# Short products that only occupy TensorE, added in the constant load, the norms and one add stage, and mostly taken out of the routers of 32 experts

## The chip, the cores and the metric

The kernel runs on one core of a Trainium2 chip. The metric is the device time of one execution in microseconds; three executions of the kernel before took 2727.85, 2704.53 and 2710.92 us, median 2710.92. TensorE (PE) runs at one of two granted clocks, 1.2 or 2.4 GHz. The profile shows it as PEclk, a share of full speed: 0.5 is 1.2 GHz, 1.00 is 2.4 GHz, and a value between them says how much of a stretch was spent at each.

## The reference, cut to what matters

An activation x of 2 x 1024 tokens with 128 features runs through six blocks, each with its own layer norm and a residual:

```
x = x + 0.5 * moe8(layernorm(x))            # softmax router, 2 of 8 experts, one shared   "f1"
x = x + causal_attention(layernorm(x))      # 16 heads of 8                                "a1"
x = x + 0.5 * moe8(layernorm(x))            #                                              "f2"
x = x + 0.5 * window_block(layernorm(x))    # rmsnorm, windowed attention, projection,
                                            # rmsnorm, router 4 of 32, 32 experts          "g1"
x = x + encoder(layernorm(x))               # attention, norm, two linear maps, norm       "b1"
x = x + 0.5 * window_block(layernorm(x))    #                                              "g2"

layernorm(x) = (x - mean) / sqrt(var + eps)
router of 32: glogits = h2 @ gate_w + gate_b; topv, topi = top_k(glogits, 4); gw = softmax(topv)
```

## The kernel before, in words

Everything is held transposed: 128 features on the partitions and 2048 tokens (T) along the free axis, cut into NCH = 4 chunks of 512 tokens (NC) or NT = 16 tiles of 128. The work is a sequence of phases. Each phase is a block with one hand-written program for each engine, ordered by semaphores; all engines meet at its end before the next phase begins (line 47 in the trace is this meeting). Tiles are named by the phase's tag: f1n_mean is the tile `mean` of the norm of block f1, g1o the second norm of g1, g1r its router, g1e its experts, b1j the last norm of the encoder. The add stage of the encoder (tag b1k) shows only as the one line 1929.

`load_constants` (line 90) issues eight DMAs on SP's queue and clears two tiles on POOL, zero_bf first. TensorE has no program in it.

`feature_norm` (line 111) stands ten times in the trace: eight centred ones (f1n, a1n, f2n, g1n, b1n, b1f, b1j, g2n) and two without centring (g1o, g2o). Sums over the 128 features are products with mean_w, a 128 x 128 tile filled with 1/128. For each chunk: `average` (TensorE, line 169) makes the mean in PSUM; `centre` (DVE, line 246) subtracts it; `squares` (ACT, line 216); `powers` (TensorE, line 179) sums the squares with four products whose moving operand is a single column; `deviations` (ACT, line 220) takes a square root, `inverse` (DVE, line 251) the reciprocal; `lay` (DVE for even chunks, POOL for odd ones, line 147) spreads it on a diagonal; `widen` (TensorE, line 185) makes of it a 128 x 512 tile in `spread`; `scale` (DVE, line 267 or 270) multiplies. TensorE's order is average(0), average(1), powers(0), average(2), powers(1), average(3), powers(2), widen(0), powers(3), widen(1) to widen(3); without centring the averages are left out and it begins with powers(0). g1n and g2n have `second`, a further stretch that makes a doubly normed copy for the window block (lines 208 and 261). A product of f32 operands shows as two LDWEIGHTS and two MATMUL instructions.

`router` (line 368) makes logits by 16 products, then DVE does the selection in many small steps counted by the semaphore `vec`; each completed step adds one. For 32 experts step 1 is the biased logits (line 460), steps 2 to 17 the sixteen MAX8, 18 to 33 the sixteen index searches, 34 the cast, 35 the copy of the largest, 36 `hit` (line 485), 37 line 487, 38 the first combine (line 488), 39 the total, 40 the reciprocal (line 494), 41 the scaling; then line 497 finishes `combine`. Meanwhile TensorE waits for given steps and runs `keep_busy`, products of mean_w and the identity into a PSUM tile `idle` that nobody reads. TensorE is in order: the 16 transposes of `combine` (line 417) stand behind them, four ACT copies (line 437) and a store on SP's queue (line 518) behind the transposes. Fourteen more such products follow the transposes, beside the copies and the store.

`experts` (line 522) is the long stage behind each router and begins with products of zeros that clear its sums. `add_to` (line 1921) is one DVE instruction that adds the encoder's result to x; TensorE has no program in it, and block g2 begins behind it.

Of the kernel before, what the change touches and what calls it, by code (L numbers as in the profile page):

```python
# [23 lines left out]
NCH = T // NC  # L24
# [5 lines left out]
def chunk(n, width=NC):  # L30
    return slice(n * width, (n + 1) * width)
# [58 lines left out]
def load_constants(nc, dram, sbuf):  # L90

    with Phase(nc, "load") as p:
        loaded = p.sem("loaded")
        zeroed = p.sem("zeroed")
        block = p.block()

        @block.sync
        def _(sp):
            for name in sbuf:
                if name in dram:  # L100
                    sp.dma_start(sbuf[name][:], dram[name]).then_inc(loaded, 16)
            sp.wait_ge(loaded, 16 * sum(name in dram for name in sbuf))

        @block.gpsimd
        def _(pool):
            pool.memset(sbuf["zero_bf"][:], 0.0).then_inc(zeroed, 1)
            pool.memset(sbuf["mean_w"][:], 1.0 / D).then_inc(zeroed, 1)
            pool.wait_ge(zeroed, 2)


def feature_norm(nc, tag, sbuf, src, dst, eps, center=True, weight=None, second=None,
# [3 lines left out]
    with Phase(nc, tag) as p:  # L115
        mean = [p.ps(f"mean{s}") for s in range(2)] if center else None
        power = [p.ps(f"power{s}", [128, NT // NCH]) for s in range(2)]
        spread = [p.ps(f"spread{n}") for n in range(NCH)]
# [17 lines left out]
        block = p.block()  # L136
        x = dst if center else src
        per_chunk = NC // 128

        @block.sync  # L140
        def _(sp):
            if early is not None:
                early.load(sp)
# [19 lines left out]

        @block.tensor
        def _(pe):
            def average(n):
                if n >= 2:
                    pe.wait_ge(centered, n - 1)
                pe.matmul(mean[n % 2][:], sbuf["mean_w"][:], src[:, chunk(n)], start=True,
                          stop=True).then_inc(mean_done, 1)  # L170

            def powers(n):
                pe.wait_ge(squared, n + 1)
                if n >= 2:
                    pe.wait_ge(dev_done, n - 1)
                    if second is not None:
                        pe.wait_ge(column, n - 1)
                for t in range(per_chunk):
                    mm = pe.matmul(power[n % 2][:, t:t + 1], square[:, chunk(n * per_chunk + t, 128)],
                                   sbuf["mean_w"][:, 0:1], start=True, stop=True)  # L180
                mm.then_inc(power_done, 1)

            def widen(n):
                pe.wait_ge(diagonals[n % 2], n // 2 + 1)
                pe.matmul(spread[n][:], sbuf["mean_w"][:], diagonal[:, chunk(n)], start=True,
                          stop=True).then_inc(spread_done, 1)

            if center:
                average(0)
                average(1)  # L190
            powers(0)
            if center:
                average(2)
            powers(1)
            if center:
                average(3)
            powers(2)
            widen(0)
            powers(3)
            for n in range(1, NCH):  # L200
                widen(n)
            for n in range(NCH if second is not None else 0):
                pe.wait_ge(diagonals2[n % 2], n // 2 + 1)
                if n >= 2:
                    pe.wait_ge(scaled, n - 1)
                else:
                    pe.wait_ge(centered, NCH)
                pe.matmul(spread2[n][:], sbuf["mean_w"][:], diagonal2[:, chunk(n)], start=True,
                          stop=True).then_inc(spread2_done, 1)
# [158 lines left out]
def router(nc, tag, sbuf, h, parts, gate, bias, combine_dram, E, K, softmax_first):  # L368
# [6 lines left out]
    with Phase(nc, tag) as p:  # L375
        logits = p.ps("logits", [128, NT, E])
        turned = [p.ps(f"turned{n}") for n in range(NCH)]
        idle = p.ps("idle", [128, 128])
# [12 lines left out]
        block = p.block()  # L391
# [7 lines left out]
        @block.tensor  # L399
        def _(pe):  # L400
            for t in range(NT):
                mm = pe.matmul(logits[:, t, :], h[:, chunk(t, 128)], gate[:, 0:E], start=True, stop=True)
            mm.then_inc(logits_done, 1)

            def keep_busy(products):

                for _ in range(products):
                    pe.matmul(idle[:], sbuf["mean_w"][:], sbuf["ident"][:], start=True, stop=True)

            for steps_done, products in ([(1, 8), (5, 6), (21, 11), (37, 3), (40, 3)] if softmax_first else  # L410
                                         [(1, 8), (17, 11), (33, 3), (34, 5), (35, 3), (36, 3), (37, 3),
                                          (40, 3)]):
                pe.wait_ge(vec, steps_done)
                keep_busy(products)
            pe.wait_ge(combine_done, 1)
            for t in range(NT):
                mm = pe.transpose(turned[t // 4][0:E, chunk(t % 4, 128)], combine[:, t, :],
                                  sbuf["ident"][:])
                if t % 4 == 3:
                    mm.then_inc(turned_done, 1)  # L420
            keep_busy(14)
# [645 lines left out]
def project(nc, tag, pieces, early, name, resid, out, load=False):  # L1067


    count = len(pieces)  # L1070
    with Phase(nc, tag) as p:
        acc = [p.ps(f"acc{n}") for n in range(NCH)]
        w, b = early[name + "_w"], early[name + "_b"]
        acc_done, added = p.sem("acc_done"), p.sem("added")
        block = p.block()

        @block.sync
        def _(sp):
            if load:
                early.load(sp)  # L1080

        @block.tensor
        def _(pe):
            early.wait(pe)
            for n in range(NCH):
                for c in range(count):
                    mm = pe.matmul(acc[n][:], w[:, c, :], pieces[c][:, chunk(n)], start=(c == 0),
                                   stop=(c == count - 1))
                mm.then_inc(acc_done, 1)

        @block.vector
        def _(dve):
            early.wait(dve)
            for n in range(NCH):
                dve.wait_ge(acc_done, n + 1)
                dve.scalar_tensor_tensor(out=out[:, chunk(n)], in0=acc[n][:], scalar=b[:, 0:1],
                                         in1=resid[:, chunk(n)], op0=ALU.add,
                                         op1=ALU.add).then_inc(added, 1)
            dve.wait_ge(added, NCH)
# [818 lines left out]
                last.then_inc(group_copied, 1)  # L1918


def add_to(nc, tag, x, y):

    with Phase(nc, tag) as p:
        added = p.sem("added")
        block = p.block()

        @block.vector
        def _(dve):
            dve.tensor_tensor(x[:], x[:], y[:], ALU.add).then_inc(added, 1)
            dve.wait_ge(added, 1)  # L1930


def encoder_block(nc, tag, sbuf, dram, x, h):

    with Phase(nc, tag) as outer:
        u = outer.sb("u", [128, T])
        early = Early(outer, dram, "enc_qkv_w", "enc_qkv_b", "enc_o_w", "enc_o_b", "enc_1_w", "enc_1_b",
                      "enc_2_w", "enc_2_b")
        feature_norm(nc, tag + "n", sbuf, x, u, EPS, early=early)
        with Phase(nc, tag + "a") as p:  # L1940
            narrow = Narrow(p, dram, positions_split=True)
            qkv_in_parts(nc, tag + "q", dram, narrow, u, early, "enc_qkv", h)
            with Phase(nc, tag + "c") as inner:
                v_true = inner.sb("v_true", [128, B, 8, 128])
                turn_values(nc, tag + "d", sbuf, dram, narrow, v_true)
                relative_bias(nc, tag + "e", sbuf, dram, narrow, v_true, h)
            narrow_attention(nc, tag + "x", sbuf, dram, narrow, causal=False)
        collect_heads(nc, tag + "y", dram, h, True, dram["bias_out"])
        project(nc, tag + "z", [h], early, "enc_o", u, u)
        feature_norm(nc, tag + "f", sbuf, u, u, 0.0)  # L1950
        transform(nc, tag + "h", u, early, "enc_1", h)
        project(nc, tag + "i", [h], early, "enc_2", u, u)
        feature_norm(nc, tag + "j", sbuf, u, u, 0.0)
        add_to(nc, tag + "k", x, u)


def mixture(nc, tag, sbuf, dram, x, h):
# [140 lines left out]
```

## Time and profile before

| | |
|---|---|
| median of the runs, us | 2710.92 (2704.53 to 2727.85) |
| the profiled execution, us | 2714.88 |
| its span from first to last instruction, us | 2713.1 |
| mean granted clock of TensorE | 0.94 |
| busy: PE, DVE, ACT, POOL | 90%, 75%, 53%, 30% |

The span is what the rows cover; the execution's own time is 1.8 us more. The table says that TensorE is the busiest engine and that it ran below full clock for some part of the time. Busy shares are means over stages with different limits, so the rows below go by stage.

### The profile page before, as it was taken

What the parts mean: (1) busy time and instruction counts of PE and PEld (TensorE: products, weight loads), DVE (VectorE), ACT (ScalarE), POOL (GpSimd) and SP (SyncE); (2) the same over time, 40 slices, a digit from 0 to 9 for tenths busy, and PEclk for the clock granted to TensorE, in tenths of its full rate; (3) what the DMA queues carried; (4) which work ended last, traced back from release to release, by engine and by line L of the source; (5) the groups of instructions that cost most, each with busy time, mean ns of one, the idle gap of its engine ahead of it and who ended that gap; (6) DMA issues with size and microseconds to landing.
All of it is one profiled execution on the core that took longest, in us unless ns stands there. A gap on an engine that the chain in (4) does not pass through costs nothing. (4 is left out here: it accounts for less than half of the span.)

```text
span 2713.1 us, 38962 instructions
## 1 busy us (share of the span) xinstructions
PE 2445.2 (90%) x12420; PEld 1467.3 (54%) x12420; DVE 2036.8 (75%) x4038; ACT 1424.8 (53%) x3042; POOL 820.0 (30%) x799
## 2 busy tenths in 40 slices
PE   8995999869988999899996599999669899999998
PEld 6773333247756555488884422222136555467887
DVE  5984877439978999278886288888248899638887
ACT  3553455625521787246665047676521487626665
POOL 3544222215536000046665100000005300016665
PEclk9997899979999999899998789999888999989999
DMA  2213111022212000034442601010222000004443
GB/s 89 83 39 91 32 45 42 6 62 88 79 43 47 1 1 1 11 120 159 148 149 63 165 21 39 22 39 5 43 51 47 5 1 1 9 26 159 154 147 123
DMA packets 104852, 166.68 MB, mean 61 GB/s; under 512 B 55170, under 2 KB 77570, under 8 KB 92850
## 3 DMA queue, kind: packets, MB, share of 16 engines
q1 hardware_dynamic: 87812, 162.77, 19.0%
q10 hardware_dynamic: 16896, 2.10, 0.5%
q8 instruction: 77, 1.26, 0.2%
q14 instruction: 67, 0.55, 0.1%
HBM read 145.36 MB, written 12.78 MB: 58 GB/s over the span
## 5 line engine op out<-in xcount | busy, mean ns | idle before, releaser
L1582 DVE TENSOR_REDUCE b1x_maxima<-b1x_m_bank 128x1 f32<-128x512 f32 x512 | 319.3, 684 | 57.4 <-PE b1x_m_bank L1516 56.6
L1602 ACT ACTIVATE b1x_probs<-b1x_e_bank 128x1024 f32<-128x1024 f32 x256 | 248.3, 1021 | 142.3 <-PE b1x_e_bank L1533 142.2
L1582 DVE TENSOR_REDUCE a1x_maxima<-a1x_m_bank 128x1 f32<-128x512 f32 (+3 forms) x384 | 191.5, 549 | 59.7 <-PE a1x_m_bank L1519 30.9
L1602 ACT ACTIVATE a1x_probs<-a1x_e_bank 128x1024 f32<-128x1024 f32 (+1 forms) x192 | 146.1, 812 | 132.7 <-PE a1x_e_bank L1533 132.5
L1516 PE MATMUL b1x_m_bank<-b1a_k_slot,b1a_q_slot 96*128 96x512 bf16 x512 | 186.7, 404 | 10.8 <-DMA b1a_q_slot<-scratch_q_parts 10.6
L1533 PE MATMUL b1x_e_bank<-b1a_q_slot,b1a_k_slot 128*128 128x512 bf16 x512 | 153.8, 383 | 1.4 <-ACT b1x_probs L1602 0.4
L1516 PE MATMUL a1x_m_bank<-a1a_k_slot,a1a_q_slot 96*128 96x512 bf16 (+3 forms) x384 | 121.3, 354 | 21.1 <-POOL a1x_mask L1467 12.3
L1548 PE MATMUL b1x_o_bank<-b1x_probs,b1a_v_aug 128*32 128x512 f32 x1024 | 136.4, 605 | 0.4 <-ACT b1x_probs L1602 0.4
L572 POOL TENSOR_TENSOR g2e_low<-g2e_hidden,g2e_high 128x512 fp32r<-128x512 f32 x64 | 110.6, 1728 | 85.3 <-ACT g2e_high L687 85.3
L572 POOL TENSOR_TENSOR g1e_low<-g1e_hidden,g1e_high 128x512 fp32r<-128x512 f32 x64 | 110.6, 1728 | 85.3 <-ACT g1e_high L687 85.3
L1516 PEld LDWEIGHTS b1x_m_bank<-b1a_k_slot,b1a_q_slot 96*128 96x128 bf16 x512 | 41.6, 97 | 166.5 <-DVE b1x_maxima L1582 128.9
L718 DVE TENSOR_TENSOR g1e_hidden<-g1e_hidden,g1e_share 128x512 f32<-128x512 f32 x128 | 114.0, 891 | 3.5 <-DMA g1e_share<-scratch_combine 1.2
L718 DVE TENSOR_TENSOR g2e_hidden<-g2e_hidden,g2e_share 128x512 f32<-128x512 f32 x128 | 114.0, 890 | 3.3 <-DMA g2e_share<-scratch_combine 1.0
L669 ACT ACTIVATE g2e_gated<-g2e_gate_up 128x512 f32<-128x512 f32 x128 | 76.6, 598 | 70.7 <-PE g2e_gate_up L634 70.7
L669 ACT ACTIVATE g1e_gated<-g1e_gate_up 128x512 f32<-128x512 f32 x128 | 76.6, 598 | 70.6 <-PE g1e_gate_up L634 70.6
L1474 POOL CAST b1x_max_parts<-b1x_rest 16x128 bf16<-16x128 f32 x16 | 4.5, 281 | 350.8 <-DVE b1x_rest L1578 350.8
L711 DVE TENSOR_TENSOR g2e_hidden<-g2e_gate_up,g2e_gated 128x512 f32<-128x512 f32 x128 | 87.7, 685 | 25.4 <-ACT g2e_gated L669 25.3
L711 DVE TENSOR_TENSOR g1e_hidden<-g1e_gate_up,g1e_gated 128x512 f32<-128x512 f32 x128 | 87.6, 685 | 25.3 <-ACT g1e_gated L669 25.2
L634 PE MATMUL g1e_gate_up<-g_h_high,g_w_high 128*128 128x512 f32 x256 | 100.1, 391 | 1.1 <-DVE g1e_hidden L711 1.0
L634 PE MATMUL g2e_gate_up<-g_h_high,g_w_high 128*128 128x512 f32 x256 | 100.1, 391 | 0.9 <-DVE g2e_hidden L711 0.8
L634 PE MATMUL g2e_gate_up<-g_h_high,g_w_low 128*128 128x512 f32 x256 | 99.6, 389 | 0.0
L634 PE MATMUL g1e_gate_up<-g_h_low,g_w_high 128*128 128x512 f32 x256 | 99.6, 389 | 0.0
(574 smaller groups left out, 6726.6 us busy)
## 6 DMA issues: line engine op xcount, KB each, us to landing
g1e_share<-scratch_combine SPq DMA_DIRECT2D x32, 1024.0 KB, 4.8
g2e_share<-scratch_combine SPq DMA_DIRECT2D x32, 1024.0 KB, 4.8
f1e_share<-scratch_combine SPq DMA_DIRECT2D x9, 1024.0 KB, 4.8
f2e_share<-scratch_combine SPq DMA_DIRECT2D x9, 1024.0 KB, 4.7
g_w<-in_win_experts SPq DMA_DIRECT2D x64, 128.0 KB, 4.4
b1e_window<-scratch_bias_table SPq DMA_DIRECT2D x16, 320.0 KB, 4.7
f_w<-in_moe_w SPq DMA_DIRECT2D x18, 256.0 KB, 4.9
a1a_k_slot<-scratch_k_parts SPq DMA_DIRECT2D x24, 192.0 KB
```

The lines of the kernel that those rows point to most:

```text
L572: engine.tensor_tensor(low[s][:], hidden[s][:], high[s][:], ALU.subtract).then_inc(low_done[j % BY_POOL == BY_POOL - 1], 1)
L634: mm = pe.matmul(gate_up[j % 2][:, which, :], a[slot][:, at], b[:, chunk(n)], start=(part == 0), stop=(part == 2))
L669: act.activation(gated[j % SLOTS][:], gate_up[j % 2][:, 0, :], ACT.Silu).then_inc(silu_done, 1)
L711: dve.tensor_tensor(hidden[s][:], gate_up[j % 2][:, 1, :], gated[s][:], ALU.mult).then_inc(product_done, 1)
L718: dve.tensor_tensor(hidden[s][:], hidden[s][:], share[slot][:, chunk(n)], ALU.mult).then_inc(hidden_done, 1)
L1474: pool.tensor_copy(into[:, 0, :], rest[:]).then_inc(cut, 1)
L1516: mm = pe.matmul(bank[:, 0:width], q_slot[s][0:MAX_ROW, qt // 4, hh, chunk(qt % 4, 128)], k_slot[s][0:MAX_ROW, hh, k0:k0 + width], start=T ...
L1533: mm = pe.matmul(e_bank[pair][:, a, 0:width], k_slot[s][:, hh, chunk(kt, 128)], q_slot[s][:, qh, hh, lo - qh * NC:], start=True, stop=True)
L1548: mm = pe.matmul(o_bank[32 * hh:32 * hh + 32, at:at + width], v_aug[:, half // 2, kt, chunk(hh, 32)], probs[u % 2][:, hh, 0:width], start= ...
L1582: dve.tensor_reduce(maxima[:, k0 // NC, col:col + 1], bank[:, 0:width], AX, ALU.max).then_inc(m_taken, 1)
L1602: act.activation(probs[u % 2][:, 2 * pair:2 * pair + 2, 0:width], e_bank[pair][:, :, 0:width], ACT.Exp, scale=scale).then_inc(exp_done, 1)
```

## The change: what it does

Products that only occupy TensorE are added in four places. In `load_constants` TensorE gets a program: after zero_bf is cleared it runs 13 products of zeros, bf16, 128 x 512. In each centred norm 4 products of mean_w and the identity stand between average(1) and powers(0); in each norm without centring 9 stand ahead of powers(0). They write to the first 128 columns of the last spread bank, which widen(3) later overwrites. In `add_to` TensorE runs 14 such products beside DVE's addition. In the routers of 32 the products at steps 1, 17, 33, 34, 35 and 36 (8 + 11 + 3 + 5 + 3 + 3 = 33 products) are removed; those at steps 37 and 40 (3 each) and the 14 behind the transposes stay. The routers of 8 are unchanged.

```diff
@@ load_constants
+        idle = p.ps("idle")
+        @block.tensor
+        def _(pe):
+            pe.wait_ge(zeroed, 1)
+            for _ in range(13):
+                pe.matmul(idle[:], sbuf["zero_bf"][:, 0:128], sbuf["zero_bf"][:], start=True, stop=True)
@@ feature_norm
+            def keep_busy(products):
+                for _ in range(products):
+                    pe.matmul(spread[NCH - 1][:, 0:128], sbuf["mean_w"][:], sbuf["ident"][:],
+                              start=True, stop=True)
...
             if center:
                 average(0)
                 average(1)
+                keep_busy(4)
+            else:
+                keep_busy(9)
             powers(0)
@@ router
             for steps_done, products in ([(1, 8), (5, 6), (21, 11), (37, 3), (40, 3)] if softmax_first else
-                                         [(1, 8), (17, 11), (33, 3), (34, 5), (35, 3), (36, 3), (37, 3),
-                                          (40, 3)]):
+                                         [(37, 3), (40, 3)]):
                 pe.wait_ge(vec, steps_done)
                 keep_busy(products)
@@ add_to
-def add_to(nc, tag, x, y):
+def add_to(nc, tag, sbuf, x, y):
+        idle = p.ps("idle", [128, 128])
+        @block.tensor
+        def _(pe):
+            for _ in range(14):
+                pe.matmul(idle[:], sbuf["mean_w"][:], sbuf["ident"][:], start=True, stop=True)
```

## Rows read from the trace of the kernel before

**Rows 1.** The page's line of the granted clock in 40 slices, in tenths.

```profile
PEclk9997899979999999899998789999888999989999
```

**Rows 2.** Busy by stretch: bounds, length, each engine's busy time, then PEclk, DMA share, GB/s.

```profile
7.70:22.24 14.54, 13.30 (x48) 7.22 (x48) 7.22 (x14) 4.87 (x10) 2.18 (x3) 1.00 0.00 0
205.10:223.30 18.20, 15.96 (x48) 9.48 (x48) 7.51 (x14) 5.03 (x10) 2.18 (x3) 0.72 0.08 19
570.90:584.08 13.18, 11.32 (x48) 6.28 (x48) 7.22 (x14) 4.93 (x10) 2.19 (x3) 1.00 0.00 0
769.86:789.83 19.97, 15.46 (x56) 7.48 (x57) 13.94 (x28) 5.24 (x11) 5.17 (x5) 1.00 0.36 132
1134.60:1150.44 15.84, 12.35 (x40) 7.80 (x40) 5.02 (x10) 4.71 (x10) 2.18 (x3) 0.68 0.00 0
2021.30:2024.10 2.80, 0.00 (x0) 0.00 (x0) 2.29 (x1) 0.00 (x0) 0.00 (x0) 0.74 0.00 0
2024.10:2051.15 27.05, 23.93 (x56) 13.09 (x57) 14.22 (x28) 4.17 (x10) 5.17 (x5) 0.65 0.27 98
2397.10:2413.84 16.74, 13.32 (x40) 9.35 (x40) 5.09 (x10) 4.70 (x10) 2.18 (x3) 0.59 0.00 0
```

**Rows 3.** The same view, one microsecond each: where the clock fell or rose.

```profile
1138.00:1139.00 1.00, 0.96 (x8) 0.88 (x8) 0.73 (x2) 0.95 (x4) 0.00 (x0) 0.79 0.00 0
1162.00:1163.00 1.00, 1.00 (x9) 1.00 (x9) 0.96 (x3) 0.63 (x1) 0.00 (x0) 0.76 0.06 16
2398.00:2399.00 1.00, 0.00 (x0) 0.00 (x0) 0.00 (x0) 0.99 (x3) 0.00 (x0) 0.55 0.00 0
2425.00:2426.00 1.00, 1.00 (x9) 1.00 (x9) 0.93 (x4) 0.26 (x1) 0.00 (x0) 0.79 0.00 0
```

**Rows 4.** Timeline: start, length, engine, line, operation; a norm at full and at half clock.

```profile
7.74 3.75 PE L169 MATMUL f1n_mean<-x,mean_w 128*128 128x512 f32 x4 [7.74 <-PEq L47]
570.96 1.96 PE L169 MATMUL f2n_mean<-x,mean_w 128*128 128x512 f32 x4 [1.32 <-PEq L47]
573.50 1.05 PE L179 MATMUL f2n_power<-mean_w,f2n_square 128*128 128x1 f32 x8 [0.58 <-ACT f2n_square L216]
2027.67 1.81 PE L179 MATMUL g2n_power<-mean_w,g2n_square 128*128 128x1 f32 x8
```

**Rows 5.** Timeline of g1's norm without centring; the project stage's last products in g1 and g2.

```profile
1128.44 4.88 PE L1087 MATMUL g1p_acc<-g1s_q,g1v_win_proj_w 128*128 128x512 f32 x11
2388.77 7.03 PE L1087 MATMUL g2p_acc<-g2s_q,g2v_win_proj_w 128*128 128x512 f32 x16
1136.78 3.85 PE L179 MATMUL g1o_power<-mean_w,g1o_square 128*128 128x1 f32 x24 [3.46 <-ACT g1o_square L216]
1143.91 5.26 PE L185 MATMUL g1o_spread<-g1o_diagonal,mean_w 128*128 128x512 f32 x6
```

**Rows 6.** Timeline of router g1r; the first row is f1r's filler, at half clock.

```profile
26.41 3.39 PE L408 MATMUL f1r_idle<-ident,mean_w 128*128 128x128 f32 x16 [0.38 <-DVE f1r_col L451]
1156.65 11.74 PE L408 MATMUL g1r_idle<-ident,mean_w 128*128 128x128 f32 x78 [0.78 <-DVE g1r_biased L460]
1165.61 0.69 DVE L497 TENSOR_TENSOR g1r_combine<-g1r_combine,g1r_scores 128x512 f32<-128x512 f32 x1
1168.23 1.91 PE L417 MATMUL g1r_turned<-ident,g1r_combine 128*32 128x128 f32 x16
1169.97 3.29 PE L408 MATMUL g1r_idle<-ident,mean_w 128*128 128x128 f32 x28
```

**Rows 7.** SP's wait in g1r; g2r by stretch, before its transposes; g2r's filler by tile.

```profile
SPq L47 <- DMA scratch_combine<-g1r_combine_T: 2.4, 1, 2.4
2430.18:2431.54 1.36, 1.36 (x14) 1.36 (x13) 0.00 (x0) 0.00 (x0) 0.00 (x0) 1.00 0.00 0
L408 PE MATMUL g2r_idle<-ident,mean_w x106: 275/275/582, 2420.5 to 2436.4; 128*128 128x128 f32 x106
```

**Rows 8.** Waits of SP in the load: the last DMA.

```profile
SPq L47 <- DMA win_gate_b<-in_win_gate_b: 2.8, 1, 2.8
```

More of the change, by code:

```diff
@@ L1953, in encoder_block @@
         feature_norm(nc, tag + "j", sbuf, u, u, 0.0)
-        add_to(nc, tag + "k", x, u)
+        add_to(nc, tag + "k", sbuf, x, u)
 def mixture(nc, tag, sbuf, dram, x, h):
```

## The prediction

> **What bounds the kernel now.** I read the page's line of the granted clock first [rows 1]: many slices stand at 7 or 8 tenths. Then I cut the trace by stage [rows 2]. Each of the ten norms is a chain over TensorE, ACT, DVE and POOL in which every product has somebody waiting, so its length goes with the granted clock. The three centred norms without `second` in [rows 2] hold the same instructions: f2n at full clock takes 13.18 us, f1n 14.54 us, a1n 18.20 us at a mean clock of 0.72. Of the two with `second`, g1n takes 19.97 us at 1.00 and g2n 27.05 us at 0.65. The two without centring run at 0.68 and 0.59. PEclk 1.00 in f1n's row hides that its beginning was slow: no clock is recorded that early, but its first four average instructions take 3.75 us against 1.96 in f2n [rows 4]. So some 24 us of 2713 go to the half clock in norms (1.4, 5.0 and 7.1 by these differences, 10.7 in the last two, counted below); that is what can be won.
>
> [Rows 3] say when it goes. In g1o the last product of the project stage ended at 1133.32 (1128.44 + 4.88, [rows 5]) and the clock fell at about 1138.6 (0.79 of the microsecond from 1138: 0.58 us at full). In g2o it fell at 2398.1, 2.3 us behind that stage's last product (2388.77 + 7.03 = 2395.80). Both fell with nothing but one-column products or nothing at all in between. [Rows 6] show the second thing: in g1r the filler of 78 instructions runs to 1168.1, while DVE's `combine` was ready at 1165.61 + 0.69 = 1166.30. The transposes stand 1.8 us behind their own filler; in g2r 1.36 us, in which PE is busy all the time [rows 7].
>
> **Prices.** A filler product is two instructions. At full clock 28 take 3.29 us, the last one's latency of about 0.2 us included, so one instruction costs 0.11 us and a product 0.22. At half clock 16 take 3.39 us: 0.21 and 0.42 [rows 6]. Eight power instructions take 1.05 us at full clock and 1.81 at half; four average instructions 1.96 and 3.75 [rows 4].
>
> **The change, part by part.**
>
> *Load.* 13 bf16 products of 512 columns: an average instruction is two passes of 512 columns, 3.75/4 = 0.94 us at half clock, hence 0.43 to 0.47 for one pass, 5.6 to 6.1 us in all, from about 1.4 to 7.0 or 7.5 (less if the clock rises on the way). SP waits 2.8 us for the last DMA [rows 8], and f1n begins at 7.74 [rows 4], so the landing was at about 7.3. The filler is hidden under that wait: 0; at most +0.3 if the clock never rises. What it buys is f1n at full clock: 14.54 - 13.18 = -1.4.
>
> *Four products in the eight centred norms.* At full clock TensorE has streamed its four average instructions by 4 x 0.43 = 1.72 us and starts the powers at 2.54 (573.50 - 570.96); the 0.8 us between wait for DVE and ACT [rows 4]. The products need 0.9. So powers(0) is late by 0.1 us, and since everything behind hangs on it, so is the norm: 8 x 0.1 = +0.8. Between ends: 0 if the latencies overlap, 0.9 each if none of the gap is usable; I take 0.1, as the gap is a measured one. At half clock the averages have streamed by 3.4 us, the powers start at 3.57 (2027.67 - 2024.10, [rows 2, 4]), and the products take 1.7: +1.6, nearly all on the path. It matters which clock a norm is entered with.
>
> In return the longest stretch without a wide product in these norms is closed, from 1.72 to 3.4 us after the start. In a1n the clock fell in that place and not in f2n with the same instructions. I expect it to stay up: 18.20 - 13.18 = -5.0. In f2n, g1n, b1n, b1f and b1j it stayed up before; nothing to win.
>
> *Add stage.* DVE's addition takes 2.29 of the stage's 2.80 us [rows 2]. 28 instructions take 3.29 us, so TensorE becomes the last of the stage: 1.0 us longer, +1.1 with the latency of the last. (Half clock: 5.9, +3.6.) Bought with it: g2n is entered at full clock, 27.05 - 19.97 = -7.1.
>
> *Nine products in g1o and g2o.* 9 x 0.22 = 2.0 us at full clock. Powers(0) starts 2.18 us into the stage anyway, behind ACT's table load and squares [rows 5]: cost 0 (to +0.1). But this does not close the gap. Behind them stand three sets of powers without a wide product, about 3 us. Before, the clock fell 2.3 and 5.3 us after the last wide product; counted from the filler's end, 2.1 us into the stage, it falls 4.4 to 7.4 us in. By then powers(0) to (2) are done at full clock and mostly widen(0) as well. Left at half clock are powers(3) (0.8 us lost) and three widenings (5.26 us instead of half, 2.6 lost). With no fall at all g1o would be shorter by these and by what powers(2) and widen(0) lost, 0.65 and 0.85: 4.9 us. G2o, 0.9 us longer [rows 2], by 5.8. So the gain is 4.9 - 3.4 = 1.5 and 5.8 - 3.4 = 2.4. Together -3.9, between 0 and -10.7.
>
> *Routers of 32.* Without the 33 products the transposes can start at 1166.35, 1.8 us earlier (g2r 1.36). But the clock will be at half. The filler of before began at 1156.65 and the clock rose at about 1162.5; in g2r 2420.5 and 2425.4 [rows 3, 7]: 5 to 6 us of unbroken products. Now unbroken work begins at step 37 (1163.6), so it rises at 1168.6 to 1169.5. Three products (1.3 us) fit between steps 37 and 40 and three more before `combine`. Eleven or twelve of the 16 transposes run at half clock, 0.1 us more each: +1.2. Net -0.7 in g1r and -0.2 in g2r; the 14 products behind run at full clock and, with the store whose landing SP waits 2.4 us for [rows 7], move along. Bounds: -1.8 and -1.4 if the clock is up already, 0 and +0.4 if all 16 are slow. DVE's chain does not wait for TensorE and stays. Experts start warm as before.
>
> One rule speaks against this part. [Rows 6] show the transposes as 16 instructions, half as many as ordinary f32 products would need. The Trainium skill, in "TensorE: Matmul & The Clock Gate", Part 4, says that transposes in transpose mode do not count as busy for the clock the way products do. By that rule the clock would rise only in the 14 closing products, and the routers would come out at some +1.7 and +2.4 us instead of -0.7 and -0.2. No row here shows a rise during transposes alone.
>
> **Sum**: -1.4 (f1n), +0.8, -5.0 (a1n), +1.1, -7.1 (g2n), -3.9, -0.9 = -16.4 us. The profiled execution took 2714.88, so 2698.5 us. It lay 4 us above the median of 2710.92; against that it is -0.5%. I keep 2698.5, since the changed kernel depends less on where the clock falls.
>
> **Rivals.**
>
> *1. The clock falls as before.* The products are few against stretches of one-column powers, and g1o fell amid them. Then a1n or another norm still falls (5 us), and g1o and g2o gain nothing: -16.4 + 5.0 + 3.9 = -7.5, 2707. For it: one norm in six that were entered at full clock fell, and the place of the fall differs from run to run. Against: in a1n the gap closed is the only long one.
>
> *2. Slower: fillers in the way.* TensorE is in order, so every product ahead of powers(0) delays the norm. If norms are entered at half clock, the filler costs 8 x 1.6 = 12.8, the nine products cost 3.8 - 2.2 = 1.6 twice, the add stage 3.6, and nothing is won: +19.6, with the routers at zero 2734. It decides once more than four or five of the ten norms enter slow. Against it: f2n, a1n, g1n and the rest start at full clock in the trace, and only f1n and g2n do not; those two get a filler ahead.
>
> *3. Transposes do not raise the clock.* Unbroken products then stop at 1166.3 and begin again behind the transposes: 16 x 0.1 = 1.6 us lost there, and about 3 us of the closing products at half clock, 1.5 us lost. g1r +1.3 to +1.7, g2r +1.7 to +2.4; total about -12, 2703.
>
> *4. More than that.* The attention stages have slow stretches too (slices with 7 or 8, [rows 1]), and shifted times may move them: +/- 10 us, in the good case with all norms warm 2682.
>
> *5. The change is not felt*: the products of zeros in the load do not raise the clock. Then f1n costs +1.6 instead of -1.4: 2701.5, inside the forecast's spread.
>
> **Numbers.** Forecast 0.60 (2690 to 2706, rival 5 in it); rival 1 0.19; rival 2 0.05; rival 3 0.09; rival 4 0.07. The range must also take the bounds of g1o and g2o (7 us further down, 4 up) and the spread of 23 us among three runs: 2685 to 2713. A median of this kernel can be told from no change at about 1%. Faster by over 1% means under 2683.8: rival 4, 0.07. Slower by over 1% means over 2738: the end of rival 2, 0.01. Within 1%: 0.92.
>
> **What would show it.** f1n's first four average instructions at about 1.95 us instead of 3.75; a1n's stage at 13.3; g2n at 20.1 and the stage ahead of it at 3.9; all centred norms at PEclk 1.00. A power row that starts 2.6 us after its norm's start, not 2.5 and not 3.4. g1o and g2o with a fall behind the first spread. Transposes that start 0.05 us behind `combine`, taking over 2.5 us, and the clock back before the experts. It would be wrong if a clock fall shows in the powers of a centred norm, if g2n is entered at 0.5 in spite of its filler, or if a router's 14 closing products run past 4 us.

## The result

The changed kernel takes 2695.91 us (median of 11 runs, 2690.7 to 2702.85). Eleven runs of the kernel before, the three known earlier among them, have a median of 2720.7 us (2704.53 to 2727.85); those three alone had 2710.92. The ratio is 0.992, with a 95% interval of 0.9901 to 0.9938. The profiled execution has a span of 2699.0 us against 2713.1, 14.1 us less. Of the runs below, one execution with the add stage's filler took 3568 us and one with the load's filler 4217 us, at mean granted clocks of 0.64 and 0.66: the medians given include them, the ratios do not.

The first profile is the changed kernel's busy time by stretch, cut like [rows 2]: bounds, length, busy time of PE, PEld, DVE, ACT and POOL, then PEclk, DMA share, GB/s. In order: f1n, a1n, f2n, g1n, g1o, the add stage, g2n, g2o.

```profile
7.65:20.85 13.20, 11.94 (x56) 7.26 (x56) 7.20 (x14) 4.93 (x10) 2.18 (x3) 1.00 0.00 0
205.33:218.96 13.63, 11.95 (x56) 7.26 (x56) 7.22 (x14) 4.93 (x10) 2.18 (x3) 1.00 0.10 25
566.03:579.25 13.22, 11.94 (x56) 7.26 (x56) 7.20 (x14) 4.93 (x10) 2.18 (x3) 1.00 0.00 0
766.35:786.34 19.99, 16.08 (x64) 8.44 (x64) 13.93 (x28) 5.24 (x11) 5.17 (x5) 1.00 0.37 132
1131.87:1147.75 15.88, 14.52 (x58) 9.72 (x59) 5.01 (x10) 4.71 (x10) 2.18 (x3) 0.68 0.00 0
2015.28:2018.93 3.65, 3.36 (x28) 3.20 (x28) 2.29 (x1) 0.00 (x0) 0.00 (x0) 1.00 0.02 4
2018.93:2038.92 19.99, 16.08 (x64) 8.45 (x64) 13.94 (x28) 3.95 (x10) 5.17 (x5) 1.00 0.35 132
2384.47:2400.30 15.83, 14.46 (x58) 9.66 (x58) 5.01 (x10) 4.71 (x10) 2.18 (x3) 0.68 0.00 1
```

Against [rows 2]: f1n 1.3 us shorter, a1n 4.6, g2n 7.1; f2n and g1n within 0.04 us of before, each with its eight added instructions. The clock stays at full in all eight centred norms. The add stage is 0.9 us longer (3.65 for 2.80). The two norms without centring won almost nothing in this execution, 0.0 and 0.9 us. The clock fell 4.4 us into each, in the middle of the one-column products; two single microseconds show where:

```profile
1136.00:1137.00 1.00, 0.98 (x6) 0.98 (x6) 0.49 (x2) 0.78 (x2) 0.43 (x1) 0.61 0.00 0
2388.00:2389.00 1.00, 0.96 (x9) 0.87 (x8) 0.87 (x3) 0.95 (x4) 0.00 (x0) 0.96 0.00 0
```

The timeline of TensorE and one row of DVE (start, length, engine, line, operation) show the two places where a filler works as meant: the load with f1n behind it, and the tail of router g1r.

```profile
1.39 5.45 PE L102 MATMUL load_idle<-zero_bf 128*128 128x512 bf16 x13 [1.39 <-POOL zero_bf L113]
7.70 1.95 PE L183 MATMUL f1n_mean<-x,mean_w 128*128 128x512 f32 x4 [0.86 <-PEq L47]
9.49 1.05 PE L177 MATMUL f1n_spread<-ident,mean_w 128*128 128x128 f32 x8
10.38 0.95 PE L193 MATMUL f1n_power<-mean_w,f1n_square 128*128 128x1 f32 x8
...
1160.64 2.93 PE L425 MATMUL g1r_idle<-ident,mean_w 128*128 128x128 f32 x12 [7.77 <-DVE g1r_biased L503]
1162.61 0.69 DVE L513 TENSOR_TENSOR g1r_combine<-g1r_combine,g1r_scores 128x512 f32<-128x512 f32 x1
1163.36 2.00 PE L433 MATMUL g1r_turned<-ident,g1r_combine 128*32 128x128 f32 x16
```

The load's 13 products end at 6.84, and f1n still begins at 7.7: nothing paid. Its four average instructions take 1.95 us instead of 3.75 [rows 4]. In g1r the transposes begin 0.06 us behind the end of `combine` (1162.61 + 0.69), not 1.8 us [rows 6], and run nearly all at full clock, 2.00 us for 1.91 before: the microsecond of the clock's return is the one in which they begin.

```profile
1163.00:1164.00 1.00, 1.00 (x9) 0.83 (x9) 0.30 (x1) 0.00 (x0) 0.00 (x0) 0.74 0.00 0
```

At 0.74 about 0.5 of that microsecond was still at half clock, so the clock was back at 1163.5, 2.9 us behind the start of the unbroken work at 1160.64 (3.2 us in g2r). The stage g1r takes 21.56 us instead of 23.64, g2r 21.38 instead of 23.45.

The ledger of this pair of traces: f1n -1.3, a1n -4.6, g2n -7.1, g1o and g2o -0.9, routers of 32 -4.1, add stage +0.9, the other five norms +0.2: -16.9. The span is only 14.1 us shorter. The rest, +2.8 us, lies in stages whose code is unchanged: the routers of 8 (+1.2, +0.7), the 32-expert stages (+1.4, +1.5) and others are longer, two stages of the encoder (tags b1e and b1y) are shorter by 1.9 and 1.6. Such stages differ between executions of one kernel too. Added up, they take 2490.2, 2491.8 and 2493.5 us in three traces of the kernel before and 2493.2 and 2493.5 in two of the changed kernel, so the pair has the lowest of the three on its one side.

### The profile page after: what moved, and what is told of

It reads as the page before. It is cut to its first block and busy times, and to the rows that moved or that the text cites. A ratio compares the mean times of both kernels' runs of the same rounds, so it can differ in the third digit from the quotient of the medians.

```text
span 2699.0 us, 38915 instructions
## 1 busy us (share of the span) xinstructions
PE 2424.6 (90%) x12364; PEld 1454.6 (54%) x12429; DVE 2034.6 (75%) x4038; ACT 1424.0 (53%) x3042; POOL 819.0 (30%) x799
## 5 line engine op out<-in xcount | busy, mean ns | idle before, releaser
L1532 PE MATMUL b1x_m_bank<-b1a_k_slot,b1a_q_slot 96*128 96x512 bf16 x512 | 186.4, 404 | 12.6 <-DMA b1a_q_slot<-scratch_q_parts 11.7
L1549 PE MATMUL b1x_e_bank<-b1a_q_slot,b1a_k_slot 128*128 128x512 bf16 x474 | 144.7, 382 | 3.3 <-ACT b1x_probs L1618 0.8
L650 PE MATMUL g1e_gate_up<-g_h_high,g_w_low 128*128 128x512 f32 x256 | 99.7, 389 | 0.0
```

The costliest lines, as they stand in the source:

```text
L650: mm = pe.matmul(gate_up[j % 2][:, which, :], a[slot][:, at], b[:, chunk(n)], start=(part == 0), stop=(part == 2))
L1532: mm = pe.matmul(bank[:, 0:width], q_slot[s][0:MAX_ROW, qt // 4, hh, chunk(qt % 4, 128)], k_slot[s][0:MAX_ROW, hh, k0:k0 + width], start=T ...
L1549: mm = pe.matmul(e_bank[pair][:, a, 0:width], k_slot[s][:, hh, chunk(kt, 128)], q_slot[s][:, qh, hh, lo - qh * NC:], start=True, stop=True)
```

## The experiments

Each kernel is told as an edit of the kernel before or of the changed one. Ratios are to the kernel before, timed beside it. "Stage" is from the first instruction of a phase to that of the next.

**The four products in the centred norms alone.**

```diff
@@ kernel before, feature_norm (keep_busy as in the change)
                 average(1)
+                keep_busy(4)
             powers(0)
```

> The kernel before plus the four products in each of the eight centred norms, nothing else. Theory A (the clock in the norms is the gain, and a usual execution of the kernel before loses it in more norms than the one profiled): 5 to 14 us faster than before, and no centred norm that is entered at full clock falls; f2n stays at 13.2 us. f1n and g2n are still entered at half clock and get 1.6 us longer each where the clock does not rise (g2n 28.7). Theory B (the gain is the routers' queue): within 3 us of before. Theory C (products stand in the way): every full-clock norm 0.9 us longer, the kernel slower.

Measured: 2704.06 us, ratio 0.9949 (0.9931 to 0.9966). It is the largest single part. No norm that was entered at full clock fell. For the two that are entered at half clock 1.6 us more was expected where the clock does not rise. In both it rose: g2n is shorter, 22.8 us instead of 27.05, and f1n is 0.8 us longer, 15.4 instead of the 14.55 of [rows 2]. The busy line of g2n and the timeline of its beginning:

```profile
2023.63:2046.42 22.79, 18.90 (x64) 10.15 (x64) 13.95 (x28) 3.96 (x10) 5.17 (x5) 0.87 0.31 115
```

```profile
2023.67 3.75 PE L177 MATMUL g2n_mean<-x,mean_w 128*128 128x512 f32 x4 [4.05 <-PEq L47]
2027.22 1.91 PE L171 MATMUL g2n_spread<-ident,mean_w 128*128 128x128 f32 x8
2028.92 1.20 PE L187 MATMUL g2n_power<-mean_w,g2n_square 128*128 128x1 f32 x8
```

The powers start 5.25 us behind the first average, not 3.54 [rows 2, 4]: the price of 1.7 us is paid in full. But eight power instructions then take 1.20 us, not 1.81: the clock has come back in them. Averages and filler together are an unbroken stretch of wide products; the clock is back 5.8 us behind its start and not 19 us, and the mean clock of the stage goes from 0.65 to 0.87. Stage by stage, against means over the traces without the four, some 8 to 10 us of this run's gain are accounted for, where the ratio's interval says 9 to 19; an f1n whose clock rises late was not met with in a trace with the four alone.

**The add stage's filler alone.**

```diff
@@ kernel before, add_to
+            for _ in range(14):
+                pe.matmul(idle[:], sbuf["mean_w"][:], sbuf["ident"][:], start=True, stop=True)
```

> The kernel before plus the 14 products beside the encoder's addition, nothing else. Theory A: the last norm of the encoder and the add stage together go from 15.94 to 16.8 us, g2n is entered at full clock and goes from 27.05 to 20.0: 6 us faster. Theory B: g2n unchanged, 1 us slower.

Measured: 2714.53 us, ratio 0.9984 (0.9963 to 1.0006). In the trace g2n takes 19.93 us, as expected; b1j with the add stage takes 21.43 and not 16.8, since here b1j lost the clock (4.6 us). The total does not stand clear of no change: 6 us is two thousandths, as much as the interval reaches to either side.

**The cut in the routers of 32 alone.**

```diff
@@ kernel before, router
-                                         [(1, 8), (17, 11), (33, 3), (34, 5), (35, 3), (36, 3), (37, 3),
-                                          (40, 3)]):
+                                         [(37, 3), (40, 3)]):
```

> The kernel before with the 33 products taken out of each router of 32, nothing else. By the forecast's term: transposes partly at half clock, g1r 0.7 and g2r 0.2 us shorter, the kernel within 1 us. By what the changed kernel's trace showed (transposes at full clock, 2.1 us shorter each): 4 us faster. By the theory that transposes do not raise the clock: 3 to 4 us slower.

Measured: 2716.3 us, ratio 0.9998 (0.9979 to 1.0017). The stages take 23.17 and 22.94 us, 0.5 us shorter each, with the transposes partly at half clock:

```profile
1172.17 2.93 PE L416 MATMUL g1r_idle<-ident,mean_w 128*128 128x128 f32 x12 [7.77 <-DVE g1r_biased L494]
1174.89 2.76 PE L424 MATMUL g1r_turned<-ident,g1r_combine 128*32 128x128 f32 x16
```

```profile
1176.00:1177.00 1.00, 1.00 (x8) 0.77 (x7) 0.00 (x0) 0.76 (x2) 0.00 (x0) 0.69 0.00 0
```

By the last row the clock is back at 1176.6, 4.5 us behind the start of the unbroken work (4.8 in g2r), and nine and ten of the 16 transposes had started at half clock. This is close to the forecast's step, 0.5 and 0.5 us for 0.7 and 0.2. So both lengths occur: 2.76 us of transposes here, 2.00 in the changed kernel's trace. Over the six traces with the short list and its closing products, g1r took 21.56, 23.17, 23.13, 23.11, 21.55 and 20.21 us, g2r 21.38, 22.94, 21.34, 22.95, 21.38 and 22.93. With the long list it was 23.64 to 23.67 and 23.45 to 23.46 in all seven. The mean is 1.5 us less in g1r and 1.3 in g2r. That the total shows none of it is within its interval. The profiled execution is one of the bad ones: f1n took 21.2 us, and f2n and b1j fell too.

**The load's filler alone.**

```diff
@@ kernel before, load_constants
+            pe.wait_ge(zeroed, 1)
+            for _ in range(13):
+                pe.matmul(idle[:], sbuf["zero_bf"][:, 0:128], sbuf["zero_bf"][:], start=True, stop=True)
```

> The kernel before plus the 13 products of zeros while the constants load, nothing else. Theory A: the load stage ends at 7.7 as before, f1n goes from 14.55 to 13.2 us in the profile; if in a usual execution of the kernel before f1n never gets to full clock, up to 6 us faster. Theory B (zeros do not raise the clock): f1n's first four products still take 3.75 us, no gain.

Measured: 2718.75 us, ratio 1.0001 (0.9981 to 1.0022). Neither expectation held: f1n takes 17.80 us. It is entered at full clock, but loses it 5.2 us into the norm, in the second set of powers, behind average(2) and not in the gap ahead of the first powers. Busy by stretch, f1n and the microsecond of the fall:

```profile
7.65:25.45 17.80, 15.96 (x48) 9.38 (x48) 7.51 (x14) 5.04 (x10) 2.18 (x3) 0.71 0.00 0
12.00:13.00 1.00, 1.00 (x10) 0.91 (x8) 1.00 (x2) 0.00 (x0) 0.00 (x0) 0.92 0.00 0
```

In a1n of the kernel before it is the same place, 5.1 us into the norm that begins at 205.10:

```profile
210.00:211.00 1.00, 1.00 (x6) 0.98 (x6) 0.62 (x2) 0.34 (x1) 0.00 (x0) 0.58 0.00 0
```

**Load and four together.** The edits of the first and the fourth experiment.

> The kernel before plus the 13 products of zeros in the load and the four products in the centred norms. Alone the load's products brought nothing in the runs, since f1n lost the clock again behind its first averages; with the four it should hold: f1n 13.2 us instead of 15.4 (four alone) or 17.8 (load alone), 1 to 3 us faster than the four alone, 0.994 of before. If the load's zeros are of no use, f1n stays at 15.4 us and the ratio at 0.995.

Measured: 2708.55 us, ratio 0.9964 (0.9948 to 0.9981). F1n is 13.21 us: the two hold what neither has alone (17.80 and 15.4). The 1 to 3 us that were expected beyond the four alone do not show in the total: the two ratios, 0.9964 and 0.9949, are the same within their intervals. G1o and g2o were at their longest in its trace (16.71 and 16.78 us).

**The changed kernel once more.**

> The changed kernel once more, as the yardstick for the three others of this call. Expected 0.992 of before again; all eight centred norms at full clock (13.2 us, 20.0 with the second part), g1o and g2o between 15.7 and 15.9 us, each with its fall about 4.4 us into the stage. Open: how much of each router of 32 is won, between 0.5 and 2.1 us by where the clock comes back.

Measured: 2699.08 us, ratio 0.9918 (0.9891 to 0.9944). All eight centred norms at full clock, as expected. G1o was not at 15.8 but at 12.6 us, while g2o took 15.6. The two stages, then TensorE in g1o of this execution and, for comparison, in g1o of the changed kernel's first trace:

```profile
1132.90:1145.53 12.63, 11.26 (x58) 7.76 (x58) 4.92 (x10) 4.71 (x10) 2.18 (x3) 0.86 0.00 0
2384.60:2400.20 15.60, 14.25 (x58) 9.45 (x58) 5.01 (x10) 4.71 (x10) 2.18 (x3) 0.67 0.00 1
```

```profile
1135.09 3.04 PE L193 MATMUL g1o_power<-mean_w,g1o_square 128*128 128x1 f32 x24
1137.99 1.10 PE L199 MATMUL g1o_spread<-g1o_diagonal,mean_w 128*128 128x512 f32 x2
...
1134.03 3.70 PE L193 MATMUL g1o_power<-mean_w,g1o_square 128*128 128x1 f32 x24
1137.59 2.05 PE L199 MATMUL g1o_spread<-g1o_diagonal,mean_w 128*128 128x512 f32 x2
```

The clock falls in the short stage too, but at 1139.98, 7.1 us in, behind powers(2) and widen(0), and it is back at 1143.39. In the long ones it fell 4.4 us (first trace) and 4.7 us in and stayed at half for 10.2 us.

**The changed kernel without the nine.**

```diff
@@ changed kernel, feature_norm
                 keep_busy(4)
-            else:
-                keep_busy(9)
```

> The changed kernel without the nine products ahead of the powers in g1o and g2o. Forecast's step: the nine postpone the fall and are worth 1.5 and 2.4 us, so this is 4 us slower than the changed kernel. New theory (they only rule out the early falls, about 1 us into the stage, and are worth 1 us where one would have come): g1o and g2o 15.7 to 16.8 us, the kernel within 2 us of the changed one.

Measured: 2702.19 us, ratio 0.994 (0.9917 to 0.9963), 3 us above the changed kernel timed beside it, with intervals that overlap. G1o and g2o took 15.70 and 15.71 us. The times don't decide between the theories; the traces do, taken together. Without the nine g1o and g2o took between 15.70 and 16.84 us in all nine traces, mean 15.96 and 16.43. With them, in the four traces of kernels whose order is the changed kernel's, they took 15.88, 12.61, 12.60, 12.61 and 15.82, 15.61, 12.61, 15.54: half of them 12.6. In those four the fall came 6.7 to 7.1 us into the stage and the clock was back 3.4 us later; in the other four it came after 4.4 to 4.8 us. The means are 13.4 and 14.9, so 2.5 and 1.5 us less.

**Another order in g1o and g2o.**

```diff
@@ changed kernel, feature_norm, norms without centring
             powers(1)
-            powers(2)
-            widen(0)
-            powers(3)
-            for n in range(1, NCH):
-                widen(n)
+            keep_busy(2)
+            widen(0)
+            powers(2)
+            widen(1)
+            powers(3)
+            widen(2)
+            widen(3)
```

> The changed kernel with the order of TensorE changed in g1o and g2o alone: behind powers(1) two filler products, then widen(0), powers(2), widen(1), powers(3), widen(2), widen(3), so that no three sets of one-column products stand together. If it is their length that lets the clock fall, the clock stays at full in both stages and each takes 11 to 12 us instead of 15.8: 8 us faster than the changed kernel, 0.989 of before. If the fall comes anyway (rival: the one-column products themselves are what it takes), 15.8 to 17 us each and no gain.

Measured: 2694.45 us, ratio 0.9919 (0.9893 to 0.9946). Both stages keep the full clock throughout. Busy by stretch, then TensorE's timeline in g1o:

```profile
1130.92:1143.25 12.33, 10.29 (x62) 7.53 (x62) 4.71 (x10) 4.71 (x10) 2.18 (x3) 1.00 0.00 0
2380.42:2392.74 12.32, 10.29 (x62) 7.53 (x62) 4.71 (x10) 4.71 (x10) 2.18 (x3) 1.00 0.01 1
```

```profile
1130.97 2.25 PE L177 MATMUL g1o_spread<-ident,mean_w 128*128 128x128 f32 x18 [1.33 <-PEq L47]
1133.09 1.95 PE L193 MATMUL g1o_power<-mean_w,g1o_square 128*128 128x1 f32 x16
1134.90 0.69 PE L177 MATMUL g1o_spread<-ident,mean_w 128*128 128x128 f32 x4
1135.50 1.12 PE L199 MATMUL g1o_spread<-g1o_diagonal,mean_w 128*128 128x512 f32 x2
1136.47 0.95 PE L193 MATMUL g1o_power<-mean_w,g1o_square 128*128 128x1 f32 x8
1137.28 1.10 PE L199 MATMUL g1o_spread<-g1o_diagonal,mean_w 128*128 128x512 f32 x2
```

No two microseconds pass without a wide product. The stages are 3.5 us shorter than in the changed kernel's first trace and 0.3 us shorter than its good case; 11 to 12 us each and 8 us in all were expected. The median is the lowest of all, 4.6 us under that of the changed kernel timed beside it, but the means differ by 0.4 us and the two ratios are the same within their intervals: it beats the kernel before and not demonstrably the changed kernel. The edit moves real products and adds two filler products in each stage; no run tells apart which of the two keeps the clock up.

**The kernel before, two more executions.** No edit.

> The kernel before, unchanged, for the profile of another execution. If the profiled execution on which the forecast rested was a mild one, this one has more half clock in the norms: f1n at 17 to 21 us instead of 14.55, one or two more of the centred norms at 18 us, 15 to 26 us lost in norms against 13.5, and a time near 2718. If not, f1n near 14.5 and a sum near 13.5 us again.

> As the look before it, a third execution of the kernel before: which norms lose the clock should differ from the first two, g2n and f1n excepted, which are entered at half clock each time.

Measured: one time each, 2711.67 and 2719.19 us. The first was milder in the norms than the one that the forecast rests on: f1n 14.22, no other fell, g2n 27.23. The second: f1n 15.99, b1j slow, g2n 26.78. In the centred norms they lost 8.3 and 14.2 us; the 15 to 26 us that were expected did not show. Busy by stretch of its f1n and of b1j with the add stage:

```profile
7.65:23.64 15.99, 14.50 (x48) 7.50 (x48) 7.21 (x14) 4.82 (x10) 2.18 (x3) 0.89 0.00 0
2006.60:2027.20 20.60, 15.95 (x48) 9.51 (x48) 9.81 (x15) 3.75 (x9) 2.18 (x3) 0.70 0.00 0
```

Where nothing is done for it, f1n took 14.55, 14.22, 15.99, 21.42 and 21.24 us in five traces: mean 17.5, not 14.55. Of the six norms that are entered at full clock, five of 36 lost it in the six traces without the four products (a1n once, b1j three times, f2n once), for 4.6 to 5.9 us each. All five falls came 4.9 to 5.6 us into the norm. In the eight traces with four or eight products, none of 48 lost anything; one fell 0.3 us before its end.

**Eight instead of four.** `keep_busy(4)` becomes `keep_busy(8)` in the changed kernel.

> The changed kernel with eight products instead of four in each centred norm: what one more product costs once the gap is full. Four fit into the 0.8 us gap (0.04 us longer each, measured); four more should stand fully in the way of the powers, 4 x 0.22 = 0.9 us for each norm: f1n, a1n, f2n, b1n, b1f 14.1 us (a1n 14.5) instead of 13.2 (13.6), g1n and g2n 20.9. If something else hides them, under 0.3 us each.

Measured: one time, 2702.02 us. As expected: f1n 14.10, f2n 14.10, b1n 14.08, a1n 14.51, g1n 20.89, g2n 20.86. The timeline shows the powers right behind the last product, with no idle time, 3.57 us into the norm; with four it was 2.7.

```profile
566.34 1.96 PE L183 MATMUL f2n_mean<-x,mean_w 128*128 128x512 f32 x4 [1.32 <-PEq L47]
568.13 1.95 PE L177 MATMUL f2n_spread<-ident,mean_w 128*128 128x128 f32 x16
569.91 0.95 PE L193 MATMUL f2n_power<-mean_w,f2n_square 128*128 128x1 f32 x8
```

**Transposes alone.**

```diff
@@ changed kernel, router
-                                         [(37, 3), (40, 3)]):
+                                         []):
...
-            keep_busy(14)
+            if softmax_first:
+                keep_busy(14)
+            else:
+                for t in range(40):
+                    pe.transpose(idle[0:E, :], combine[:, t % NT, :], sbuf["ident"][:])
```

> The changed kernel with all filler products taken out of the routers of 32: those at steps 37 and 40, and the 14 behind the transposes, which are replaced by 40 more transposes of the same tiles into a bank that nobody reads. TensorE then runs 56 transposes in a row, 12 us at half clock. By the rule of the Trainium skill (TensorE: Matmul & The Clock Gate, Part 4) transposes do not raise the clock: all 56 about 0.21 us apart, the router some 3 us longer and the experts entered at half clock. If they count like products, the clock comes back 3 to 6 us behind the first of them, the later ones 0.11 us apart.

Measured: one time, 2702.83 us. The routers take 25.53 and 23.90 us, the transposes and their copies at half clock for longer. But the clock comes back amid the transposes. TensorE's timeline, then two stretches of it:

```profile
1159.84 3.60 PE L433 MATMUL g1r_turned<-ident,g1r_combine 128*32 128x128 f32 x16 [10.49 <-DVE g1r_combine L517]
1163.22 5.50 PE L441 MATMUL g1r_idle<-ident,g1r_combine 128*32 128x128 f32 x40
```

```profile
1159.80:1165.00 5.20, 5.16 (x25) 3.65 (x26) 0.00 (x0) 2.34 (x4) 0.00 (x0) 0.50 0.06 13
1165.40:1168.50 3.10, 3.10 (x31) 2.71 (x28) 0.00 (x0) 0.00 (x0) 0.00 (x0) 1.00 0.21 45
```

In 5.2 us at half clock 25 instructions start or run, in 3.1 us behind it 31. Nothing but transposes had run for 5.4 us when the clock came back (4.9 us in g2r), and TensorE had been idle for 10.49 us ahead of them.

## Why the prediction came out as it did

The time was forecast at 2698.5 us, with 2685 to 2713 around it; it is 2695.9. A change within 1% was forecast at -0.5%; it is -0.8%, whose interval reaches to -0.99%. That the time is met within 3 us is in part luck. The forecast took 16.4 us off the 2714.88 of the profiled execution; the median before is 2720.7, so the start was 5.8 us too low, and the saving was too small by about as much: 21.8 us by the ratio, 24.8 by the medians. In the sum the two errors cancel. Step by step:

**Load and f1n.** The filler is hidden, and 1.3 us are won in the profiled pair, for -1.4. As a size for the usual execution it was too small, because f1n of the profiled execution was a mild one: 4.3 us on the mean of five traces. And the forecast gave the gain to the load's products alone; the run with them alone shows f1n at 17.8, so it takes the four as well.

**Four products, price at full clock.** Forecast +0.1 each, measured 0.04. With eight the full price of 0.9 us appears, so the 0.8 us gap read from [rows 4] was the hiding place.

**Four products, price at half clock.** Half right. The 1.6 us are paid, but in g2n the clock comes back 13 us earlier, so it gets shorter by 4.3 us and not longer. In f1n, whose clock came back at the same time as in [rows 2], 0.8 us were lost. Rival 2 had every norm that is entered slow pay 1.6 us; one gained, one lost half of that.

**What they save.** The size held: a1n -4.6 for -5.0, and no norm loses the clock in any trace. Averaged over executions it is 4.1 us. The reason given did not: the forecast has the clock of a1n fall in the gap between 1.72 and 3.4 us, and it fell 5.1 us in, behind a further wide product, as did all five. That the four products keep it up is shown; why they do, 1.5 us and more ahead of the place of the fall, is not.

**Add stage and g2n.** +0.9 for +1.1, -7.1 for -7.1.

**Nine products.** In the profiled pair this step failed: -0.9 for -3.9. The forecast let the clock fall 4.4 to 7.4 us into the stage, by which time powers(0) to (2) and mostly widen(0) would be done at full clock. It fell 4.4 us in, where TensorE was only at powers(2), so powers(2) and widen(0) ran at half as before: 3.70 and 2.05 us, for 3.04 and 1.10 where the fall came late. Those two are the whole 1.5 us that were forecast for g1o. In the other traces the fall came at 4.7 or 4.8 us or at 6.7 to 7.1, and the means over all traces differ by 2.5 and 1.5 us, -4.0 in all, near the forecast; but it is a mean of two outcomes, 12.6 and 15.5 to 15.9 us. Without any fall a stage takes 12.3 us, with the two products added between, and not the 10.9 that the forecast's 4.9 and 5.8 us come to.

**Routers of 32.** Mis-sized: -4.1 in the profiled pair, -2.8 on the mean, for -0.9. The queue's delay of 1.8 and 1.36 us went as read from [rows 6, 7]. The term that failed is the clock's return: forecast 5 to 6 us behind step 37, as in the two rows of before, so that eleven or twelve transposes would be slow at a price of 1.2 us. The changed kernel's trace has it 2.9 and 3.2 us behind, with one and two slow transposes; the run with the routers' cut alone 4.5 and 4.8, with nine and ten. The delay was taken from two cases as if it were fixed, and over the six traces with the short list it lies between 2.9 and 5.3 us.

**Transposes and the clock.** In the traces 5.4 and 4.9 us of transposes alone brought the clock back. The Trainium skill, in "TensorE: Matmul & The Clock Gate", Part 4, says that transposes in transpose mode do not count as busy for the clock the way products do. These f32 transposes did, and the measurement decides. Rival 3 is out, its mechanism included.

**The size of the whole.** Putting the means over traces in place of the one pair: f1n -4.3, the other norms -4.1 + 0.2, g2n -7.1, add stage +0.9, g1o and g2o -4.0, routers -2.8, in all -21.2 us, or 0.8% of 2720.7. That is the measured ratio. Each mean rests on four to nine traces, so it agrees within some microseconds, no better. Rival 1 was wrong for the centred norms and right for g1o and g2o in the profiled pair; rival 5 is out, as f1n's averages take 1.95 us; rival 4 was not needed. What stays open is the stages whose code is unchanged. Added up they take 2487.2 to 2494.2 us, mean 2491.0, in the eight traces without the whole change, and 2492.4 to 2493.6, mean 2493.2, in the six of the changed kernel and its variants. So some 2 us may be a price of the change that no step of the forecast has; the sum would then be -19 us, 0.7%, still inside the interval.

## What to carry to other kernels

A short dependent stage on TensorE costs by the clock at which it is entered and by whether the clock falls inside it. Filler that just fits a measured gap of the stage is nearly free and kept the clock up here; what goes beyond the gap is paid in full (four products 0.04 us, eight 0.9). Filler in front of work that waits must be counted against the time left at half clock, since TensorE is in order: the routers' old filler cost 1.8 us in its own queue. Where the clock decides, one profiled execution is one draw: read the same stage in several before giving it a size. Filler ahead of g1o and g2o only shifted the odds (12.6 or 15.8 us); real products moved in between, with two filler products more, kept the clock in both stages of the one trace taken (12.3 us).

## What the hardware showed that was not expected

Transposes brought the clock back as products do (25 instructions in 5.2 us at 1.2 GHz, then 31 in 3.1 us at 2.4 GHz). Products of zeros count as well: after 13 of them and 0.9 us of idle time f1n's four average instructions take 1.95 us and not 3.75. One-column products did not always hold the clock: in g1o of the changed kernel 24 of them kept TensorE busy behind 2.25 us of filler, and it fell 2.1 us behind the filler, in another execution of the same kernel only behind the next wide products. And the delay with which the clock comes back under unbroken work differs from case to case, from 2.9 us in g1r of the changed kernel to 5.8 in g1r of the kernel before.
